# Last attention stage: norms and routing in single-step pieces, projections and small products in the single-bank ring

### Which function is being tuned?

```python
h = _rms(x, ln_w)
q = (h @ wq).reshape(B, S, NHEADS, HEAD_DIM)
k = (h @ wk).reshape(B, S, KVHEADS, HEAD_DIM)
v = (h @ wv).reshape(B, S, KVHEADS, HEAD_DIM)
q, k = _rope(q, k)
scores = jnp.einsum('bqhd,bkhd->bhqk', q, k) / np.float32(np.sqrt(HEAD_DIM))
scores = jnp.where(causal[None, None], scores, jnp.float32(-1e+30))
attn = jax.nn.softmax(scores, -1)
o = jnp.einsum('bhqk,bkhd->bqhd', attn, v).reshape(B, S, NHEADS * HEAD_DIM)
x = x + o @ wo
h = _rms(x, ff_ln_w)
logits = h @ wg
topv, topi = jax.lax.top_k(logits, TOP_K)
gate = jax.nn.softmax(topv, -1)
```

### What does the change do?

- The norms and the routing are cut into pieces that are placed at single steps: two rows or one row of a norm at a time. `ahead` lists those for the next block, `late` those for the finished one.
- The root mean squares come from `bn_stats` and `bn_aggr` (mean squared plus variance) in place of a square and a sum of each row; the squares of the finished block are taken row by row as rows are collected.
- Query, key and value projections, both transposed rows, the logits and the ranks take single banks of `TX`, one bank for each 512 columns, in place of a two-bank slot of `S`.
- The scaling on POOL is one `tensor_tensor` with a broadcast operand in place of two `tensor_scalar`.
- The rows are loaded, stored and scattered at other steps.

```diff
+            ahead = {24: ("x", 0), 28: ("stats", 0), 29: ("stats", 1), 30: ("root", 0), 31: ("norm", 0),
+                     32: ("norm", 1), 33: ("norm", 2), 34: ("norm", 3), 35: ("hstats", 0), 36: ("hstats", 1),
+                     38: ("hroot", 0), 39: ("h", 0), 40: ("h", 1), 41: ("hT", 0)}
+            late = {-22: ("x2", 0), -1: ("square", 0), 3: ("square", 1), 7: ("square", 2), 11: ("square", 3),
+                    12: ("h2root", 0), 14: ("h2", 0), 15: ("h2", 1), 16: ("HT", 0), 17: ("gate", 0),
+                    18: ("xa", 0), 19: ("lg", 0), 21: ("top", 0), 22: ("hot", 0), 23: ("ge", 0), 24: ("rank", 0),
+                    26: ("gates", 0), 27: ("place", 0)}
+            late.update((29 + j, ("meta", j)) for j in range(16))
...
-                    if b < 8 and (m in (10, 12, 14, 16, 19) or 20 <= m < 36):
-                        next(behind, None)
-                    if b < 8 and m in (24, 28, 32, 36):
-                        next(ahead, None)
+                    for b in (n // N - 1, n // N):
+                        if 0 <= b < 8 and n - 64 * (b + 1) in late:
+                            after(*late[n - 64 * (b + 1)], b)
+                    if n < 7 * N and n % N in ahead:
+                        before(*ahead[n % N], n // N + 1)
...
                 def columns(name, src, ready, b):
-                    p, old = S.take(act, (name, b))
-                    vacate(e, old)
                     e.wait_ge(dve.sem, dve.at(ready))
                     for k in range(2):
+                        p, old = TX.take(act, (name, b, k))
+                        vacate(e, old)
                         for i in range(4):
...
                 def project(kind, a, c):
                     b = a // 4 if kind == "q" else a
-                    p, old = S.take(act if kind == "v" else dve, (kind, a, c))
-                    vacate(e, old)
                     e.wait_ge(act.sem, act.at(("hT", b)))
                     for s in range(2):
+                        p, old = TX.take(act if kind == "v" else dve, (kind, a, c, s))
+                        vacate(e, old)
...
             def vector(e):
+                def moments(row, i):
+                    chain(e, dve)
+                    e.bn_stats(st6[:, i, :], row).then_inc(dve.sem, dve.tick())
+                    chain(e, dve)
+                    e.bn_aggr(mv[:, i, :], st6[:, i, :]).then_inc(dve.sem, dve.tick())
...
+                def rms_rows(name, b, k, w):
+                    y = y2[:, b % 2, :, :]
+                    if k == 0:
+                        e.wait_ge(act.sem, act.at((name + "root", b)))
+                        e.reciprocal(rs[:, 2, :], rs[:, 1, :]).then_inc(dve.sem, dve.tick())
+                    for i in (2 * k, 2 * k + 1):
+                        chain(e, dve)
+                        e.scalar_tensor_tensor(h[:, i, :], y[:, i, :], rs[:, 2, i:i + 1], w, ALU.mult, ALU.mult
+                                               ).then_inc(dve.sem, dve.mark((name, b)))
...
-                    e.wait_ge(pe.sem, pe.at(key))
                     for s in range(2):
-                        e.tensor_tensor(tr_[:, s, :, :], S.of(key),
-                                        rope[:, s, w, :].unsqueeze(1).to_broadcast([128, 2, 512]), ALU.mult
-                                        ).then_inc(dve.sem, dve.mark(key))
+                        e.wait_ge(pe.sem, pe.at((kind, a, c, s)))
+                        e.tensor_tensor(tr_[:, :, s, :], TX.of((kind, a, c, s)).unsqueeze(1).to_broadcast([128, 2, 512]),
+                                        rope[:, :, w, :], ALU.mult).then_inc(dve.sem, dve.mark((kind, a, c, s)))
...
                 def scale(n):
                     nk = 128 * (n // 4 % 4) + 128
                     e.wait_ge(dve.sem, dve.at(("inv", n)))
-                    for r in range(2):
-                        e.tensor_scalar(ef[:, n % 7, r, 0:nk], ef[:, n % 7, r, 0:nk], zr[:, n % 7, r:r + 1], None,
-                                        ALU.mult).then_inc(pool_.sem, pool_.mark(("p", n)))
+                    e.tensor_tensor(ef[:, n % 7, :, 0:nk], ef[:, n % 7, :, 0:nk],
+                                    zr[:, n % 7, :].unsqueeze(2).to_broadcast([128, 2, nk]), ALU.mult
+                                    ).then_inc(pool_.sem, pool_.mark(("p", n)))
```

More of the change, by code:

```diff
@@ L1955, in phase_d @@
             previous = dict(zip(turned[1:], turned))
+            ahead = {24: ("x", 0), 28: ("stats", 0), 29: ("stats", 1), 30: ("root", 0), 31: ("norm", 0),
[6 more added lines that the diff above has]
+            late.update((29 + j, ("meta", j)) for j in range(16))
             def steps(before, after, project, scores, spread, turn, times, out_proj, collect):
-                for _ in before(0):
-                    pass
+                for m in sorted(ahead):
+                    before(*ahead[m], 0)
                 for n, key in projects:
@@ L1962, in steps @@
                         project(*key)
[L1963 to L1967, removed]
+                for n in range(9 * N):
                     if n < 8 * N:
@@ L1983, in steps @@
                     if n >= 14 and n % 4 == 2 and (n - 14) // 4 < 2 * N:
[L1984 to L1987, removed]
-                    if b < 8 and (m in (10, 12, 14, 16, 19) or 20 <= m < 36):
-                        next(behind, None)
-                    if b < 8 and m in (24, 28, 32, 36):
-                        next(ahead, None)
-                for _ in behind:
-                    pass
+                        collect((n - 14) // 4)
+                    for b in (n // N - 1, n // N):
[3 more added lines that the diff above has]
+                        before(*ahead[n % N], n // N + 1)
             def idle(*a):
@@ L1998, in sync, with before @@
             def sync(e):
-                def before(b):
+                def before(piece, k, b):
+                    if piece != "x":
+                        return
                     if b >= 2:
@@ L2002, in before @@
                         e.wait_ge(dve.sem, dve.at(("lg", b - 2)))
+                    elif b:
+                        e.wait_ge(dve.sem, dve.at(("norm", 0)))
                     e.dma_start(xb[:], xout[:, 4 * b:4 * b + 4, :]).then_inc(c_x.sem, c_x.mark(("x", b), 16))
@@ L2010, in before, with after @@
                         e.dma_start(tok[:], D["tok"]).then_inc(c_in.sem, c_in.mark("all", 16))
[L2011 to L2027, removed]
+                def after(piece, k, b):
+                    if piece == "x2":
+                        if b < 7:
+                            e.wait_ge(dve.sem, dve.at(("norm", b + 1)))
+                        else:
+                            e.wait_ge(c_o.sem, c_o.at(("x", b - 1)))
+                        e.dma_start(xb[:], xout[:, 4 * b:4 * b + 4, :]).then_inc(c_x.sem, c_x.mark(("x2", b), 16))
+                    elif piece == "HT":
+                        e.wait_ge(dve.sem, dve.at(("h2", b)))
+                        e.dma_start(D["hrow"][512 * b:512 * b + 512, :].rearrange("(i p) d -> p i d", p=128), h[:]
+                                    ).then_inc(c_h.sem, c_h.mark(("h", b), 16))
+                    elif piece == "lg":
+                        e.wait_ge(dve.sem, dve.at(("xa", b)))
+                        e.dma_start(xout[:, 4 * b:4 * b + 4, :], xb[:]).then_inc(c_o.sem, c_o.mark(("x", b), 16))
                 def project(kind, a, c):
@@ new lines, in columns, with before, after @@
+                            e.transpose(p[:, 128 * i:128 * i + 128], src[:, i, 128 * k:128 * k + 128], ident[:]
+                                        ).then_inc(pe.sem, pe.mark((name, b, k)))
+                    pe.mark((name, b), 0)
+                def before(piece, k, b):
+                    if piece == "hT":
+                        columns("hT", h, ("h", b), b)
+                        if b == 0:
+                            e.wait_ge(c_in.sem, c_in.at("all"))
+                def after(piece, k, b):
+                    if piece == "HT":
+                        columns("HT", h, ("h2", b), b)
+                    elif piece == "lg":
+                        p, old = TX.take(dve, ("lg", b))
+                        vacate(e, old)
+                        e.wait_ge(act.sem, act.at(("HT", b)))
+                        for i in range(4):
+                            for k in range(2):
+                                e.matmul(p[:, 16 * i:16 * i + 16], HT[:, k, 128 * i:128 * i + 128], wg[:, k, :],
+                                         start=(k == 0), stop=(k == 1)).then_inc(pe.sem, pe.mark(("lg", b)))
+                    elif piece == "rank":
+                        p, old = TX.take(dve, ("rank", b))
+                        vacate(e, old)
+                        e.wait_ge(dve.sem, dve.at(("hot", b)))
+                        e.matmul(p[:, 0:64], below[:], hot[:].rearrange("p i e -> p (i e)"), start=True, stop=False)
+                        for i in range(1, 4):
+                            for j in range(i):
```

(154 more changed lines are left out.)

94 lines of the change are left out of this document (9 added, 85 removed).

### What does the profiler show before the change?

The page is one execution under the profiler, slowest core; times in us unless marked ns, Lnnn a source line. Parts: engine busy times, 40 slices in busy tenths (PEclk is TensorE's granted clock), DMA queues, the critical chain, the costliest instruction groups (busy, mean ns, idle before and its releaser), DMA issues.

```text
span 5134.2 us, 69115 instructions
## 1 busy us (share of the span) xinstructions
PE 4292.3 (84%) x23426; PEld 2569.5 (50%) x23426; DVE 3145.0 (61%) x7309; ACT 1924.3 (37%) x4453; POOL 2108.7 (41%) x1896
## 2 busy tenths in 40 slices
PE   4798888988888968988578898989898989949995
PEld 1454444444444426765434454545444445437774
DVE  6787887877888855567445656465656555522223
ACT  1243434435353532322134444444444444511111
POOL 1000000000000004441056777777777776848885
PEclk6799999999999989999889999999899999979998
DMA  3111121111211137741321111111111111048888
GB/s 99 23 32 40 21 40 31 29 35 25 43 26 30 19 96 195 204 119 31 128 65 28 45 25 45 30 41 38 37 46 28 46 33 38 22 121 205 204 206 225
DMA packets 332120, 358.54 MB, mean 70 GB/s; under 512 B 177327, under 2 KB 257863, under 8 KB 330903
## 3 DMA queue, kind: packets, MB, share of 16 engines
q1 hardware_dynamic: 280888, 276.81, 20.9%
q0 software_dynamic: 47984, 76.34, 7.4%
q10 hardware_dynamic: 2898, 0.98, 0.1%
HBM read 212.35 MB, written 81.89 MB: 57 GB/s over the span
## 4 chain that ended last, share of the span: by engine, by line
PE 56%; DVE 26%; DMA 7%; issue 4%; POOL 3%; ACT 3%; SPq 1%; ACTq 0%; DVEq 0%; POOLq 0%
PE PS L2105 6%; PE PS L2120 6%; DVE a_mm L1265 6%; PE PS L2152 6%; DMA e_xg<-hrow,e_mt 5%; PE PS L2135 4%; PE PS L2162 3%; PE PS L914 3%; PE PS L854 2%; PE PS L1611 2%; DVE d_t L2317 2%; PE PS L881 2%; PE PS L2123 2%; PE PS L719 2%; PE PS L892 1%
## 5 line engine op out<-in xcount | busy, mean ns | idle before, releaser
L2389 POOL TENSOR_SCALAR d_ef<-d_ef,d_zr 128x128 f32<-128x128 f32 (+3 forms) x1024 | 1098.9, 1089 | 228.7 <-DVE d_zr L2333 224.0
L1265 DVE TENSOR_REDUCE a_mm<-PS 128x2 f32<-128x384 f32 (+4 forms) x1152 | 673.0, 610 | 236.4 <-PE PS L858 234.6
L1019 ACT ACTIVATE a_PT<-PS 128x512 f32<-128x512 f32 x896 | 514.9, 602 | 616.3 <-PE PS L892 401.7
L1318 POOL DMA_INDIRECT list<-a_tok,slots x64 | 63.1, 986 | 1552.7 <-ACT a_PT L1019 1512.8
L2202 ACT ACTIVATE d_ef<-PS,d_nm 128x128 f32<-128x128 f32 (+3 forms) x1024 | 528.9, 524 | 361.8 <-DVE d_zr L2333 315.1
L2324 DVE TENSOR_REDUCE d_nm<-PS 128x2 f32<-128x768 f32 (+3 forms) x512 | 420.3, 821 | 374.0 <-PE PS L2123 372.3
L2120 PE MATMUL PS<-d_k,d_q 64*128 64x128 f32 (+3 forms) x2048 | 432.1, 500 | 127.1 <-ACT d_ef L2202 67.0
L854 PE MATMUL PS<-a_K,a_Q 96*128 96x192 bf16 (+4 forms) x2048 | 423.8, 286 | 51.8 <-DVE a_mm L1265 23.4
L2135 PE MATMUL PS<-ident,d_ef 128*128 128x128 f32 x2560 | 370.4, 281 | 30.6 <-ACT d_tf L2213 17.9
L2317 DVE TENSOR_TENSOR d_t<-PS,d_rope 128x1024 f32<-128x1024 f32 x160 | 188.5, 1219 | 314.1 <-PE PS L2105 303.6
L854 PEld LDWEIGHTS PS<-a_K,a_Q 80*128 80x128 bf16 (+1 forms) x2048 | 182.0, 104 | 358.1 <-DVE a_mm L1265 99.7
(11 more groups left out here) (344 smaller groups left out, 8095.7 us busy)
## 6 DMA issues: line engine op xcount, KB each, us to landing
e_we<-in_exp SPq DMA_DIRECT2D x79, 768.0 KB, 5.6
d_q<-d_rr SPq DMA_DIRECT2D x512, 64.0 KB, 2.0
bc_big<-in_exp SPq DMA_DIRECT2D x63, 384.0 KB, 4.3
d_k<-d_rr SPq DMA_DIRECT2D x256, 64.0 KB, 2.0
yrow<-bc_ob SPq DMA_DIRECT2D x63, 256.0 KB, 4.6
a_Q<-scr SPq DMA_DIRECT2D x384, 32.0 KB
scr<-a_qsp SPq DMA_DIRECT2D x24, 384.0 KB, 3.0
acc<-d_zero POOLq DMA_DIRECT2D x2, 4352.0 KB, 37.2
```

The lines of the kernel that those rows point to most:

```text
L1019: e.activation(PT[:, 4 * (n % 2) + q4, :], RS.of(("exp", n, q4))[:, :], ACT.Exp, scale=S0).then_inc(act.sem, act.mark(("exp", n, q4)))
L1265: e.tensor_reduce(mm[:, i % 2, kind, c:c + len(gs)], RP.of(("top", b, u, kind, gs[0]))[:, 0:len(gs) * n].rearrange("p (g k) -> p g k", g=l ...
L2389: e.tensor_scalar(ef[:, n % 7, r, 0:nk], ef[:, n % 7, r, 0:nk], zr[:, n % 7, r:r + 1], None, ALU.mult).then_inc(pool_.sem, pool_.mark(("p" ...
```

### How fast was the old version?

| quantity | value |
| --- | --- |
| profiled execution, its own time | 5135.95 us |
| its span | 5134.2 us |
| mean granted TensorE clock | 0.92 |
| PE busy over the span | 4292.3 us (84%) |
| DVE busy | 3145.0 us (61%) |
| POOL busy | 2108.7 us (41%) |
| ACT busy | 1924.3 us (37%) |
| chain that ended last: PE / DVE | 56% / 26% |

### What was predicted before the run?

The prediction took TensorE to bound the attention stage, with its idle time and slow clock to be won. Waits of 156 us, less 50 taken back, plus 30 for the clock gave 136 us less: 5,008 us, range 4,945 to 5,075 us.

### Did it help?

Change in run time: -3.6%.

The changed kernel takes 4956.13 us (median of 8 runs, 4951.29 to 4960.04), the kernel before 5140.6 us (median of 8, 5129.87 to 5147.57). The ratio is 0.9642, with a 95% interval of 0.9631 to 0.9652: 184.5 us less.

What follows compares the result with a forecast made beforehand.

Steps and rivals of the forecast that it cites:

- What bounds the stage: In the attention stage, TensorE bounds; its idle time of about 27 us a block and the slow clock can be won.
- the main cause: VectorE's lumps of norm work delay maxima; scores and transposed rows wait 67.0 and 47.7 us for ScalarE; pieces remove most.
- The second cause: TensorE's 41.2 us of waits for the rotation's products to free a slot go with the move to single banks.
- The 50 us taken back: About 50 us off the gain: projections and transposes compete for three banks, and VectorE's total work stays nearly the same.
- the three waits that the forecast counted: TensorE's waits for ScalarE to empty ring slots, 67.0 and 47.7 us, and for the rotation's products, 41.2 us: together 156 us.
- The clock: Granted clock 0.95 to about 0.98 over some 1,900 us of stage, half in busy time: about 30 us gained.
- The mean square: The squares, four times 605 ns in a row, were named within VectorE's lump of norm work, without their own term.
- POOL's scaling: Merged scaling on POOL should be cheaper, but TensorE hardly waits for POOL, so nothing was counted for it.
- The strongest rival of the forecast: Broadcast operand makes POOL's tensor_tensor twice as slow an element; POOL exceeds a block's 234 us, kernel near 5,220 us; slower: 0.07.

### Why was the prediction right in direction, and where its sizes were off?

The forecast was 5008 us, 134 us under the 5142.37 us that it started from; 4956.13 us were measured, 184.5 us under the 5140.6 us of before, and inside the range of 4945 to 5075 us. What bounds the stage and the main cause were named rightly. The second cause was put down to the wrong line, and its number came out right by luck.

**What bounds the stage.** It said that TensorE bounds it and that only its idle time, some 27 us in each of eight blocks, and the slow clock behind it can be won. That held. From the first to the last score product the stage fell from 1892.2 to 1712.8 us: 135.3 us of TensorE's idle time and 44.1 us of its busy time. The products are the same and the granted clock rose from 0.95 to 0.99, so the latter is put down to the clock.

**The main cause, named rightly.** It said that lumps of norm work on VectorE delay the row maxima, hence the exponentials, hence the next free slot for the scores. Gathering the pieces again in the old steps, with all else as in the changed kernel, brought 93.3 us back (5049.4 us), with waits of TensorE for the exponentials up to 7.3 us, where the changed kernel has 2.4 us at most. Ahead of the longest of them, one layer norm held VectorE for 10.5 us while two finished score products, one in each slot, waited for their maxima. Placing the norms and the routing as pieces of one step is the largest part of the gain, half of it. How much of that comes of the cutting and how much of the new steps was not tested.

**The second cause, put down to the wrong line.** It said that the 41.2 us in which TensorE waited for the rotation's products go with the move to the ring of single banks. They did go, but not by that step. With the projections and small products put back in the two-slot ring the kernel took 4963.6 us, 7.4 us more, and those waits were 1.4 us. Only when VectorE and ScalarE also went back to waiting for a whole projection did the waits return (41.5 us) and the time rise to 5013.9 us. What did it is that each half is handed over as soon as it is done: 50.3 us with the clock that it brings. A slot came free 4.87 us after its projection began instead of 6.06 us. The forecast read the diff by its buffers and passed over the waits that moved inside the loop. The single-bank layout invites the halves, but the two-slot ring allows them too.

**The 50 us taken back had the right size for another reason.** They stood for projections and transposes that compete for three banks and for VectorE's total work. Moving to the ring cost nothing that can be measured; with it the kernel was 7.4 us faster. Yet of the three waits that the forecast counted, 156 us, 42.1 us for the exponentials were left, and 13.1 us of transposes that wait for freshly normed rows were new: 101 us gone, where 156 less 50 makes 106. Half of those 42.1 us belong to the merged scaling on POOL, for with two separate scalings they were 21.2 us.

**The smaller waits were passed over.** All listed waits of TensorE went from 221 us to some 84 us, 136 us less. The other 36 us are waits that the forecast had no term for, such as those of the scaled rows' transposes for ScalarE's copies (17.9 us before, none after) and of the products with the values for VectorE's (16.4 us, then 5.7).

**The clock was undersized,** 30 us for 44.1 us. The forecast charged it on half of the stage. With the pieces gathered again, four score products took 2.08 us right after a 7.3 us wait, at a granted clock of 0.50, and 1.13 us before it, at 1.00: there the lower clock fell upon work. The clock also rose a little more than forecast, to 0.99 for 0.98.

**The mean square was left out of the sum.** It was seen that the squares are part of the lump, but their cheaper form got no term. With lumps, two-slot ring and old readers kept, it took 23.9 us away (5125.1 to 5101.2 us, both with the merged scaling). That is about its plain length: 8 rows in each of 8 blocks at 609 ns for 1,025 ns (605 and 420) make 26.6 us.

**POOL's scaling was not nothing.** The forecast held it off the path, since TensorE waits for POOL only 11 us. Merged in one operation it is shorter, 1894 ns for 2 x 1571, and alone in the kernel before it took some 10 us away (ratio 0.998, 0.9969 to 0.999); where these come from is not shown, as TensorE's idle time stayed (209.2 and 209.1 us). In the changed kernel it costs: with two separate scalings again the time was 4933.7 us, 22.4 us less. Beside a merged scaling, operations of VectorE are held up: the row multiply took 854 ns on the mean with it and 552 ns with two scalings, 485 ns where nothing was in the way. VectorE was busy 1118.81 us of the stage with it for 1083.14 without, and TensorE's waits for the exponentials came to 42.1 us with it and to 21.2 us without. In the kernel before, VectorE was held up as well, busy 1104.67 us for 1085.87, without a loss in the time. That the sign turned is measured; why a held operation costs time when the norms are spread and none in the lumps was not tested.

The strongest rival of the forecast, a broadcast operand that doubles the cost of an element, is refuted: at 512 elements the scaling with the broadcast operand took 1063 ns, and the rotation's subtraction with two full operands 1269 ns.

On how a scaling holds VectorE up, the Trainium skill, page "SBUF — State Buffer", section "SBUF: two separate sides", says that VectorE and GpSimd share a pair of ports under an exclusive lock, which whichever of them starts first holds for its whole instruction; on VectorE's side this goes for operations in a two-port mode or with two inputs in SBUF. With the merged scaling the trace agrees: a subtraction of 0.41 us took 1.49 us and ended 0.15 us behind the scaling of 1.89 us that had begun before it, and of 48 subtractions and row multiplies that began during such a scaling none ended before it. With two separate scalings it doesn't: 38 of 57 ended over 0.05 us before the scaling in which they had begun, one of them after 0.84 us and 0.58 us ahead of the scaling's end. The measurement decides: a separate scaling held VectorE for a part of its length only. POOL's busy share doesn't set the cost either, for with separate scalings POOL was busy 1399.07 us of the stage for 942.23 and VectorE was held up less.

Added up by medians, along the path from before: scaling 15.5 us, mean square 23.9 us, ring with hand-over by halves 51.8 us, pieces 93.3 us; 184.5 us together. By the ratios, each to the kernel before timed beside it, the same steps are 10, 26, 50 and 97 us. In the changed kernel the scaling's sign has turned, so its share belongs to the order in which one counts.

### What carries over to other kernels?

Where engines walk one list of steps in order, ask of each long stretch of side work what stands behind it, and compare its length with what the ring of buffers covers: 10.5 us of norms ahead of the maxima for a ring of two slots cost 7.3 us; in pieces of one or two rows, no wait for the exponentials was over 2.4 us. When a large product feeds another engine, let the reader start on the first half; here that was worth some 50 us and needed no new buffer. And look for the effect of a longer instruction on the engine beside it, not only on its own queue: a scaling that was 40% shorter in sum made the kernel 22 us slower once the norms were spread over the steps.

### What did the runs show of the hardware?

In the kernel with the pieces gathered again, an operation of four elements on VectorE took 1.82 us in the middle of a lump, for 0.17 us at its shortest, and ended 0.04 us behind a merged scaling of 1.48 us that had begun after it; in the changed kernel one of 256 elements took 1.49 us for 0.41 us beside a merged scaling of 1.89 us. I had counted nothing for such neighbours, since POOL was off the path of the waits. With two separate scalings in the changed kernel the latter operation took 0.84 us at most, and it could end before the scaling did. For 512 elements POOL's `tensor_tensor` took 1063 ns with a broadcast operand and 1269 ns with two full ones, and its `tensor_scalar` with a pointer 1571 ns. After a wait of 7.28 us TensorE's granted clock was 0.50 for 1.00, and four products took 2.08 us for 1.13.
